# A recurrence step filled up with matmuls on zeros to 1120 columns in place of 1400

## The diff under test

`BUSY` is 1120 in place of 1400. Nothing else differs. A step whose placed pieces have 1024 columns gets 96 columns of zeros in place of 376, a step without pieces 1120 in place of 1400, and a step with 1120 or more none.

```diff
 WARM_N = 512
-BUSY = 1400
+BUSY = 1120
```

## The computation

```python
def step(carry, xs):
    r, state = carry
    qt, kt, vt = xs
    r = decay * r + kt * vt
    retained = (qt * r).reshape(B, D)
    inp = retained @ Wi.T + bi
    gate = jax.nn.sigmoid(inp @ Wg.T + bg)
    blended = gate * state + (1.0 - gate) * inp
    state = jnp.tanh(blended @ A.T + inp @ Bm.T)
    out = state @ Wo.T + bo
    return ((r, state), out)
...
x = x + attention(layernorm(x)); x = x + recurrence(layernorm(x)); x = x + ffn(layernorm(x))
```

## Baseline

| what | value |
|---|---|
| time, median of 3 executions | 193.9 us (193.66 to 198.66) |
| span of the profiled execution, slowest core (its own time is not listed apart from the three) | 192.1 us |
| spans of the 8 cores | 186.7 to 192.1 us |
| mean granted TensorE clock of the cores | 0.820 to 0.981 |
| PE, DVE, ACT, POOL busy on the slowest core | 175.4, 134.3, 83.4, 59.3 us |
| line 1042, `ps_warm`: matmuls, busy | 234, 74.6 us |
| share of `ps_warm` in the chain that ended last | 20% |

### Profiler output for the unedited kernel

The page is one execution under the profiler, slowest core; times in us unless marked ns, Lnnn a source line. Parts: engine busy times, 40 slices in busy tenths (PEclk is TensorE's granted clock), DMA queues, the critical chain, the costliest instruction groups (busy, mean ns, idle before and its releaser), DMA issues.

```text
span 192.1 us, 5756 instructions; the slowest of 8 cores (186.7 to 192.1 us)
## 1 busy us (share of the span) xinstructions
PE 175.4 (91%) x2310; PEld 140.9 (73%) x2310; DVE 134.3 (70%) x491; ACT 83.4 (43%) x295; POOL 59.3 (31%) x138
## 2 busy tenths in 40 slices
PE   7674869999999999999999999999999999999893
PEld 2471759898789896876899898775997676667452
DVE  5779774669877568899985769879465546854482
ACT  3445612464356565643433454322334332356241
POOL 4454530502315457455234345211033100000300
PEclk9995587578888888888888888888888888889999
DMA  4999920000000000000000000000000000000000
GB/s 74 256 315 337 327 88 3 2 3 0 5 0 3 3 0 5 0 3 2 3 0 3 2 3 3 0 31 0 3 0 5 3 0 31 0 5 29 2 0 29
DMA packets 3339, 7.59 MB, mean 40 GB/s; under 512 B 496, under 2 KB 1648, under 8 KB 2928
## 3 DMA queue, kind: packets, MB, share of 16 engines
q1 hardware_dynamic: 3312, 7.22, 12.3%
HBM read 6.69 MB, written 0.52 MB: 38 GB/s over the span
## 4 chain that ended last, share of the span: by engine, by line
PE 69%; DVE 18%; issue 3%; DMA 3%; POOL 3%; ACT 2%; SPq 1%; DVEq 0%; POOLq 0%
PE ps_warm L1042 20%; PE ps_rec L1062 10%; PE ps_rec L1067 7%; PE ps_a L1104 6%; PE ps_x L1080 5%; PE ps_rec L1156 4%; DVE gs_hi L716 4%; DVE gs_lo L719 3%; PE ps_gu L1194 3%; DMA wr<-in_wr 3%; PE ps_x L1086 3%; PE ps_x L1216 2%; PE ps_gu L1062 2%; PE ps_f L1080 1%; DVE rec L876 1%
## 5 line engine op out<-in xcount | busy, mean ns | idle before, releaser
L1042 PE MATMUL ps_warm<-warm 128*128 128x512 f16 (+2 forms) x234 | 74.6, 394 | 1.2 <-DVE warm L702 1.2
L542 ACT ACTIVATE trip<-ps_rec 128x8 f32<-128x8 f32 x112 | 20.7, 184 | 70.2 <-PE ps_rec L1067 69.6
L716 DVE TENSOR_TENSOR gs_hi<-trip 128x8 f16<-128x8 f32 x128 | 26.1, 204 | 34.1 <-ACT trip L542 32.6
L1062 PEld LDWEIGHTS ps_rec<-gs_hi,a_hi 128*128 128x128 f16 x448 | 32.7, 98 | 14.1 <-DVE gs_hi L716 12.1
L1062 PE MATMUL ps_rec<-gs_hi,a_hi 128*128 128x4 f16 x448 | 38.1, 170 | 1.5 <-DVE gs_hi L716 1.2
L1062 PE MATMUL ps_rec<-gs_hi,a_lo 128*128 128x4 f16 x448 | 36.5, 167 | 0.0
L719 DVE TENSOR_TENSOR_SCAN gs_lo<-trip,gs_hi 128x24 f16<-128x24 f32 x128 | 32.4, 253 | 4.4
L1062 PEld LDWEIGHTS ps_rec<-gs_hi,a_lo 128*128 128x128 f16 x448 | 30.1, 100 | 0.7 <-issue 0.5
L1042 PEld LDWEIGHTS ps_warm<-warm 128*128 128x128 f16 x234 | 22.1, 104 | 11.0 <-issue 6.0
L1067 PE MATMUL ps_rec<-gs_lo,a_hi 128*128 128x4 f16 x448 | 27.9, 167 | 1.9 <-DVE gs_lo L719 1.6
L1067 PEld LDWEIGHTS ps_rec<-gs_lo,a_hi 128*128 128x128 f16 x448 | 19.4, 97 | 3.0 <-DVE gs_lo L719 2.5
(11 more groups left out here) (190 smaller groups left out, 323.2 us busy)
## 6 DMA issues: line engine op xcount, KB each, us to landing
w_in<-in_gate SPq DMA_DIRECT2D x1, 1024.0 KB, 11.0
w_in<-in_up SPq DMA_DIRECT2D x1, 1024.0 KB, 13.3
w_in<-in_down SPq DMA_DIRECT2D x1, 1024.0 KB, 15.9
xin<-in_x SPq DMA_DIRECT2D x4, 128.0 KB, 10.8
cin<-in_ctx SPq DMA_DIRECT2D x1, 512.0 KB, 7.3
out<-ot SPq DMA_DIRECT2D x4, 128.0 KB, 1.7
wk<-in_wk SPq DMA_DIRECT2D x1, 256.0 KB, 4.6
wv<-in_wv SPq DMA_DIRECT2D x1, 256.0 KB, 4.8
```

Of the source, the lines that this page charges most:

```text
L542: act.activation(trip[s.p][:, (k + 1) * B:(k + 2) * B, :, 2].rearrange("p b h -> p h b"), halves(rec_bank(s, k * B), s)[:, :, k * B:(k + 1 ...
L716: dve.tensor_tensor(gs_hi[q][:, :, :, 2], triples[:, :, :, 1], triples[:, :, :, 2], ALU.mult)\
L1042: pe.matmul(ps_warm[:, 0:w], warm[:, 0:P], warm[:, 0:w], start=True, stop=True)
L1062: pe.matmul(out(m), w[:, k2, m * P:(m + 1) * P], gs_hi[q][:, :, k2, 2], start=False, stop=False, skip_group_check=True)
```

## A guess before measuring

Each recurrence step was taken as bound by the later of the matmul-Tanh-DVE chain and TensorE's in-order queue; +17 us for slow steps, less some 6 and about 2, was stated as net +8 us: 201 us, range 188 to 215.

## Measured

Change in run time: +4.5%.

| what | before | 1120 columns |
|---|---|---|
| time, median of 6 executions each | 195.53 us (193.43 to 198.66) | 203.2 us (202.2 to 206.75) |
| ratio, 95% interval | | 1.0451 (1.0377 to 1.0525) |
| spans of the 8 cores in the profile | 186.7 to 192.1 us | 195.5 to 201.8 us |
| mean granted clock of the cores | 0.820 to 0.981 | 0.796 to 0.869 |
| line 1042: matmuls, busy on the slowest core | 234, 74.6 us | 231, 54.9 us |

The medians are of all six executions; the ratio leaves out those in which one die ran longer at a lower clock, so it isn't the quotient of the two medians (1.039), and the profiled execution of the changed kernel, 203.58 us, is one of those left out.

The account below looks back on a forecast made before the run.

Parts of the forecast that it names:

- fewer columns give nothing at the full clock: Recurrence at the full clock: the chain needs about 1.00 us a step, so fewer filler columns save nothing there.
- The gain of 0.04 us a step on cores held at 0.81: Recurrence steps at granted clock 0.81: at most 0.04 us less wait for TensorE each, 5 us over 128 steps.
- the clock would fall repeatedly on every core: TensorE in the recurrence: activity already marginal with 1400 columns, so 1120 bring repeated falls to 1.2 GHz on every core.
- a fifth fewer columns in each step: A 1.00 us step with 1120 columns issues a fifth fewer, about what the stretched 1400-column steps issue.
- a low step would cost 1.49 - 0.23 = 1.26 us: A step at 1.2 GHz: 1.49 us before, less 0.23 us for 280 columns; 0.26 us more than a warm one.
- 64 low steps at 0.26 us, 17 us: Recurrence: if half of the 128 steps run at 1.2 GHz, each 0.26 us over a warm one, +17 us.
- 6 us in steps that are long anyway: Recurrence: steps stretched already, which last that long anyway, swallow some 6 us of the loss.
- 2 us in those already low: Steps already cold with 1400 columns get cheaper: about 10 x 0.23 = 2 us saved.

## Looking back

### Why the prediction came out right, and which step of it did not

The prediction was 201 us (188 to 215), slower; measured were 203.2 us, and a ratio of 1.0451 to the kernel before (1.0377 to 1.0525). The main cause is TensorE's clock: with 1120 columns a core spends 60.2 us of the recurrence at 1.2 GHz, on average, where it spent 9.8 us with 1400. On the slowest core that is 52 of 127 step intervals. Its recurrence lasts 153.4 us, where the longest before lasted 143.1 us and that of the one core that never fell 138.3 us; of the 15.1 us between the first and the last, 14.3 lie in those 52 intervals.

- That fewer columns give nothing at the full clock, since the chain of matmul, Tanh and two DVE instructions needs 1.00 us, was right: 24 steps in 24 us before and after, at a clock of 1.00. The gain of 0.04 us a step on cores held at 0.81 went unseen, as no core stood there in the profile after.
- That the clock would fall repeatedly on every core was right (2 to 4 falls a core, 22 in all, against 0 to 3 and 12), but it is the smaller part. The prediction reasoned from falls alone and left out how a core comes back. The mean stay at 1.2 GHz went from 6.5 to 21.9 us, the longest from 13.7 to 61.4 us. With 1120 columns in the first 32 steps alone there were no more falls than before (11) and stays of 21.7 us on average, for 1.4% of time.
- Its reason, a fifth fewer columns in each step, was too coarse. In the changed kernel the last 30 steps, with 1120 columns and no float32 matmuls, kept the full clock on every core. With a stretch without filler forced late in the recurrence, steps of 1120 float16 and bfloat16 columns brought the clock back 6.8 us after its fall on seven of eight cores and 10.2 on one (10.2 us on all with 1400). What counted was the filler in the steps that carry float32 matmuls, 77 of the 128. With 1400 columns put back only in the steps that carry float32 pieces no stay lasted over 6.8 us, and the time was 196.6 us beside 197.0 for the kernel before. With 1400 put back only in the others stays of 24 to 34 us remained on seven of eight cores (200.2 us, ratio 1.0107). Most of these steps lie early, so that place and type go together; a test of the type alone is thinner. With 1120 columns a step behind a longer gap late in the kernel, float16 filler had all eight cores back within four steps, the last two of which stream bfloat16 pieces; with 1024 of the 1120 columns of the filler streamed in float32 three of the eight stayed low through these and through seven more filled so.
- That a low step would cost 1.49 - 0.23 = 1.26 us was right for steps of filler alone (1.25 us) and wrong for those with a float32 piece (1.39 us). Behind 96 columns the first float32 weight load, 0.29 us, is the longer of the two, and the matmul behind it takes 0.55 us in place of 0.42.
- The sum (64 low steps at 0.26 us, 17 us, less 6 us in steps that are long anyway and 2 us in those already low) makes 9 us, not the 8 that the prediction states, and it came near by offsets. The slowest core had 52 low steps, fewer than 64, but each was 0.39 us over a step of 0.99 us, so 20.3 us in place of 17. The 6 us were well judged: 6.0 of the 20.3 lie in steps that last longer on the core that never fell, too. And the core with the longest recurrence before had already lost 4.8 us (143.1 - 138.3), where the sum takes 2 off. The net on these two cores' recurrences is 10.3 us (153.4 - 143.1). That the total came within 2.2 us of the 201 is partly luck.

On the weight load the Trainium skill bears, "TensorE: Matmul & The Clock Gate", section "Weight-path perf modes — Fast Weight Load (FWL) and DoubleRow": the fast load works for 128 weights whose type is not FP32. This case's traces agree: a weight load of the projections in float32 (line 1104) takes 297 ns on average in the changed kernel, one of the float16 zeros 104 ns.

What stays open: why the clock stays low in the float32 steps. Whether TensorE stands for those 0.13 us a step, or something else in a float32 matmul matters, was not separated; the runs show the type and the longer step together, and that it's the type rather than the place of these steps rests on three cores of one execution.

### What to carry to other kernels

Count how long the clock stays down, not only how often it falls: filler that is enough in one stage can fail to win the clock back in another. Look at what stands behind the filler: ahead of float32 matmuls, 96 columns were shorter at 1.2 GHz than the first weight load, and the low step was 0.13 us longer than the columns alone would make it. Cut filler stage by stage rather than everywhere; here the 376 columns beside the float32 pieces were needed, and with them in place 280 of the 1400 in the other steps could go without a measured loss.

### What the runs showed of the hardware

- Full coverage by matmuls does not mean that the clock rises. On core 0 of the changed kernel the records of PE, whose ends are modelled, cover 24.00 of the 24.00 us from 36 to 60 us (the second and third figures of the line below: the length and PE's busy time), and the clock is 0.50 throughout. The Trainium skill, "TensorE: Matmul & The Clock Gate", section "What's actually happening", says that the throttled state is the default and activity releases it; on these rows the busy time of PE can't be read as that activity.

```profile
36.00:60.00 24.00, 24.00 (x297) 21.63 (x297) 15.47 (x65) 10.61 (x46) 4.80 (x10) 0.50 0.01 2
```

- Steps of the same 1120 columns in different types last 1.25 us (float16) and 1.39 us (float32 behind 96 columns of float16) at 1.2 GHz, and both 0.99 to 1.00 us at 2.4 GHz, where the chain hides the difference.
